# Cross attention with transposed scores less their maximum, and maxima and exponentials over two PSUM banks at once

## The chip, the cores and the metric

The kernel runs on all 8 cores of one Trainium2 chip. Each core works on its own 2 of the 16 sequences, with no traffic between cores. The metric is the device time in microseconds of the slowest core, the median over runs; lower is better. Everything is float32 except a causal mask and the last layer's quantised products.

## The reference

Six residual layers, each followed by a layer norm: self attention, cross attention, a routed feed forward layer ("lora" below), latent attention, cross attention again, and a quantised gated feed forward layer ("bit"). The change is in the two cross attentions only (T = 128 queries, 128 context keys, 32 heads of 8 dimensions, rotary angles from a position side input):

```python
q = (x @ Wq).reshape(b, n, 32, 8)
k, v = jnp.split(ctx @ Wkv, 2, axis=-1)
q = apply_axial_rope(q, pos_map)
k = apply_axial_rope(k, ctx_pos_map)
logits = jnp.einsum('bqhd,bkhd->bhqk', q, k) / np.sqrt(8)
w = jax.nn.softmax(logits, axis=-1)
attn = jnp.einsum('bhqk,bkhd->bqhd', w, v).reshape(b, n, 256)
return attn @ Wout + bout
```

## The kernel before

A core does 12 units, one for each layer and sequence: unit 2 is cross attention 0 on sequence 0, unit 3 the same on sequence 1, units 6 and 7 latent attention, units 8 and 9 cross attention 1, units 10 and 11 the bit layer. Each engine's program is written by walking one hand-written list, `SCHEDULE`, with a string of step names for each unit; `walk` calls each step's function for that engine in the order of the list. `>` in front of a name means that the step belongs to the next unit, `<` to the one before. Engines run their own list strictly in order and wait on named semaphores, so a step that waits holds everything written behind it on that engine.

A cross unit works on 8 groups of 4 heads. For each group:

- `S` (PE, L555): one product, 64 rows deep and 512 columns wide, writes scores with queries on the partitions. Its key operand `kdiag` holds the keys four times, each multiplied by a head mask (POOL, L1359, four instructions of 128x512 per unit).
- `R` and `M` (DVE, L1058 and L1066): the row maximum of each head, then scores less that maximum into `shifted`.
- `X` (ACT, L841): the exponential, 128x512.
- `PT` (PE, L564, then ACT, L850): four transposes of the probabilities and two copies out of PSUM.
- `PV` (PE, L588): four products with 32 output rows each, side by side in the array; a column of ones in `v_cross` gives the sum of probabilities.
- `PO` (ACT L858, PE L595, DVE L1101 and L1103): copy, transpose back, reciprocal, multiply.

Around them stand the projections: `q`, `qT` (projection, rotation by `rotate` on DVE at L1010 and L1016, the sum on POOL at L1340, transposes), `kx`, `kT` (the same for keys, L484, L1345, L490), `v` (L454), `oT` (L611), the output projection `y` (L633) and the layer norm `stats`, `var` (DVE), `rs` (POOL, L1374, written in the step `var`), `xn` (DVE, L1130). A step `prep` in units 2 and 3 multiplies weights of the latent layer (L646, L651), and `ternary` in units 7 to 9 rounds the bit layer's weights on DVE (L1083, L1085, L1087, 128x2048 each). Scores of two groups are in flight in banks 0 and 1, transposed probabilities in banks 2 and 3, outputs in banks 4 and 5; `front` (bank 6) serves the projections, `back` (bank 7) the rest. Weights come by DMA from SP's queue, those of cross attention 1 with all others at the start.

## Time and profile before

| | us |
|---|---|
| median of 3 runs | 260.51 (259.2 to 261.03) |
| the profiled execution | 257.71 |
| its span on the slowest core (core 6) | 255.6 |
| spans of the 8 cores | 251.2 to 255.6 |

| engine | busy us | share of the span |
|---|---|---|
| PE, products and transposes | 215.6 | 84% |
| PE, weight loads | 145.3 | 57% |
| DVE | 174.2 | 68% |
| ACT | 120.5 | 47% |
| POOL | 68.4 | 27% |

A matmul record's end is modelled and matmuls are pipelined, so a busy PE is not PE at its full rate. A float32 product leaves two records in the trace, a transpose one. A windows row gives the busy time and (instructions) of PE, PE weight loads, DVE, ACT and POOL, in that order. "Idle before" is what an engine waited in front of an instruction, and for whom. PEclk is the granted clock of TensorE, where 1.00 is 2.4 GHz and 0.50 is 1.2 GHz.

### The profile page before, as it was taken

Reading aid. Unit: us, or ns where it says so; the run is one execution under the profiler, and the core shown is the slowest. Engines: PE = TensorE matmul, PEld = TensorE weight load, DVE = VectorE, ACT = ScalarE, POOL = GpSimd, SP = SyncE. Lnnn points to the kernel's source line nnn. Section 1 sums busy time; section 2 is a strip of 40 time slices with the busy share of each in tenths; the row PEclk is TensorE's granted clock in tenths of the full one; section 3 lists DMA queues with packets and bytes.
Section 4 is the critical chain, followed back from the end, with each engine's and each line's share of the span. In section 5 each row is a group of like instructions: output and inputs, shape, how many; then the busy total and the mean of one; then the engine's idle time right before and its main releaser. Section 6 shows DMA issues by size and latency. Waiting matters only on the chain.

```text
span 255.6 us, 4323 instructions; the slowest of 8 cores (251.2 to 255.6 us)
## 1 busy us (share of the span) xinstructions
PE 215.6 (84%) x1448; PEld 145.3 (57%) x1448; DVE 174.2 (68%) x450; ACT 120.5 (47%) x289; POOL 68.4 (27%) x91
## 2 busy tenths in 40 slices
PE   8489997898999899888898899989898899683662
PEld 8134454465645458767786789878574355351131
DVE  0296465685668862684488665797898857769983
ACT  2045444347665574676323253334345465644450
POOL 3044017216201000501473033465317300012111
PEclk9999997999999999999999999999999979979555
DMA  5689999200040019300000000000005000000001
GB/s 97 185 188 320 329 277 319 95 0 0 3 164 0 4 67 268 162 0 3 0 1 4 0 0 3 0 3 0 0 0 190 0 0 3 0 0 3 1 0 41
DMA packets 9365, 17.43 MB, mean 68 GB/s; under 512 B 4256, under 2 KB 6560, under 8 KB 8320
## 3 DMA queue, kind: packets, MB, share of 16 engines
q1 hardware_dynamic: 9344, 17.16, 22.4%
...
HBM read 16.89 MB, written 0.26 MB: 67 GB/s over the span
## 4 chain that ended last, share of the span: by engine, by line
PE 53%; DVE 23%; issue 9%; ACT 6%; POOL 5%; DMA 3%; SPq 0%; POOLq 0%; DVEq 0%; ACTq 0%
PE bank L555 10%; PE bank L564 7%; PE bank L588 6%; DVE row_max L1058 3%; PE bank L728 3%; PE bank L520 3%; PE bank L524 3%; DVE shifted L1066 3%; DMA w_self<-in_self_qkv 3%; PE bank L633 2%; PE bank L693 2%; POOL kdiag L1359 2%; PE bank L463 2%; DVE xs L1130 2%; PE bank L583 2%
## 5 line engine op out<-in xcount | busy, mean ns | idle before, releaser
L1058 DVE TENSOR_REDUCE row_max<-bank 128x4 f32<-128x512 f32 x48 | 32.8, 684 | 12.0 <-PE bank L555 10.6
L841 ACT ACTIVATE probs<-shifted 128x512 f32<-128x512 f32 x48 | 30.3, 632 | 20.1 <-DVE shifted L1066 19.4
L1066 DVE TENSOR_TENSOR shifted<-bank,row_max 128x512 f32<-128x512 f32 x48 | 33.2, 691 | 4.2
L850 ACT COPY probsT<-bank 128x256 f32<-128x256 f32 x96 | 30.7, 370 | 5.4 <-PE bank L564 5.0
L564 PE MATMUL bank<-ident,probs 128*128 128x128 f32 x192 | 32.5, 294 | 0.0
L555 PE MATMUL bank<-kdiag,qkT 64*128 64x512 f32 x80 | 30.8, 640 | 0.8 <-DVE shifted L1066 0.6
L1374 POOL TENSOR_TENSOR rs<-var,minus_half 128x1 f32<-128x1 f32 x12 | 6.6, 548 | 88.5 <-DVE var L1126 88.5
L564 PEld LDWEIGHTS bank<-ident,probs 128*128 128x128 f32 x192 | 22.1, 148 | 9.1 <-issue 7.1
L858 ACT COPY ov_sb<-bank 128x128 f32<-128x128 f32 x40 | 10.6, 265 | 25.3 <-PE bank L588 24.6
L588 PE MATMUL bank<-probsT,v_cross 128*32 128x128 f32 x256 | 17.0, 300 | 5.9 <-ACT probsT L850 5.1
L1359 POOL TENSOR_TENSOR kdiag<-qkT,cross_mask 128x512 f32<-128x512 f32 x16 | 17.2, 1106 | 3.2 <-ACT qkT L809 3.2
L1101 DVE RECIPROCAL rec<-bank 128x4 f32<-128x4 f32 x48 | 8.5, 176 | 13.7 <-PE bank L595 12.6
L588 PEld LDWEIGHTS bank<-probsT,v_cross 128*32 128x32 f32 x256 | 7.6, 112 | 13.1 <-issue 7.0
L1391 POOL TENSOR_TENSOR kdiag<-kdiag 128x512 f32<-128x512 f32 x8 | 10.6, 1324 | 14.4 <-DVE kdiag L1053 7.3
L555 PEld LDWEIGHTS bank<-kdiag,qkT 64*128 64x128 f32 x80 | 8.6, 184 | 8.1 <-issue 4.6
L1103 DVE TENSOR_TENSOR o_sb<-bank,rec 128x32 f32<-128x32 f32 (+2 forms) x48 | 11.3, 235 | 1.7
L595 PE MATMUL bank<-ident,ov_sb 128*128 128x128 f32 x40 | 12.2, 305 | 0.0
L1345 POOL TENSOR_TENSOR qk<-rot_a,rot_b 128x256 f32<-128x256 f32 x4 | 3.8, 952 | 25.3 <-DVE rot_b L1016 25.3
L595 PEld LDWEIGHTS bank<-ident,ov_sb 128*128 128x128 f32 x40 | 5.9, 148 | 7.6 <-issue 6.1
L1130 DVE TENSOR_SCALAR xs<-z,mv,rs 128x256 f32<-128x256 f32 x12 | 7.0, 586 | 4.6 <-POOL rs L1374 4.6
L520 PE MATMUL bank<-qcT,w_cat 128*128 128x128 f32 x64 | 8.8, 281 | 1.4 <-issue 0.9
L693 PE MATMUL bank<-xT,w_lora_w 128*128 128x128 f32 x64 | 9.8, 275 | 0.0
...
## 6 DMA issues: line engine op xcount, KB each, us to landing
...
```

The costliest lines, as they stand in the source:

```text
L520: mm = pe.matmul(front[:, j * T:(j + 1) * T], w_cat[:, HG * g + j, 0:128], qcT[:, s, :], start=True, stop=True)
L555: mm = pe.matmul(sbank[:, :], qkT[rows, s, g * 2 // ph.groups, :], keys.rearrange("p h t -> p (h t)"), start=not ph.causal, stop=True)
L564: mm = pe.transpose(pT_bank[j // 2][:, j % 2 * T:(j % 2 + 1) * T], probs[:, g % 2, j, :], ident[:, :])
L588: mm = pe.matmul(pv_bank[g % 2][OVW * j:OVW * (j + 1), 0:T], v[:, s, h * step:h * step + OVW], probsT[:, g % 2, j, :], start=True, stop=True)
L595: pe.transpose(pv_bank[g % 2][:, T:2 * T], ov_sb[:, g % 2, :], ident[:, :]).then_inc(sem["po_ps"], 1)
L693: pe.matmul(bank[q][:, f * T:(f + 1) * T], w["lora_w1"][:, c, cols], xT[:, s, c, :], start=(f == 0 and c == 0), stop=False, skip_group_che ...
L841: nc.scalar.activation(probs[:, g % 2, :, :], shifted[:, g % 2, :, :], ACT.Exp, scale=float(ph.scale)).then_inc(sem["p_exp"], 1)
L850: nc.scalar.copy(probsT[:, g % 2, 2 * j:2 * j + 2, :].rearrange("p h t -> p (h t)"), pT_bank[j][:, 0:2 * T]).then_inc(sem["pT_sb"], 1)
L1058: V.tensor_reduce(row_max[:, g % 2, :], s_bank[g % 2][:, :].rearrange("p (h t) -> p h t", h=HG), AX_X, ALU.max).then_inc(sem["row_max"], 1)
L1066: V.tensor_tensor(shifted[:, g % 2, :, :], s_bank[g % 2][:, :].rearrange("p (h t) -> p h t", h=HG), bc(row_max[:, g % 2, :], 2, T), ALU.su ...
L1130: V.tensor_scalar(xs[:, (ph.index + 1) % 2, s, :], z[:, s, :], mv[:, s, 0:1], rs[:, s, :], ALU.subtract, ALU.mult).then_inc(sem["xn_ready" ...
L1359: P.tensor_tensor(kdiag[:, s, HG * g:HG * (g + 1), :], bc(qkT[:, s, 2 + chunk, :], 1, HG), bc(mask, 2, T), ALU.mult).then_inc(sem["k_diag" ...
```

## The change

The cross units are rebuilt. The scores are first made as before, but 16 heads at a time: `S_quad` issues four products of 32 rows each, into the four banks 0 to 3, which are now one tensor `scores`. `row_max_cross` takes the negated maximum over two banks in one instruction (1024 elements) and writes it beside the queries, into every second column of a widened query tile `qx`; the keys' tile `kx` has ones in those places. `E_step` transposes the widened queries (PE), copies them (ACT) and multiplies them by head masks (POOL, two 128x512 instructions) into `qdiag`. `C_step` then makes the scores a second time, transposed and with the maximum already taken off: two products of 64 rows and 512 columns into two banks. `X_cross` takes the exponential of both banks in one instruction, straight from PSUM into what `PV` reads. `PV_cross` makes the outputs, already transposed, and the sums, by a second set of products with ones; `N_step` divides, on 128x128. The steps `M`, `PT`, `PO` and `oT` are gone from the cross units, and `kE` (four transposes and a copy of the widened keys) is new. The lists of units 1, 2, 3, 7, 8, 9 and 10 are rewritten, and cross attention 1's weights use the tiles of cross attention 0's, so their DMA waits for that layer's end.

```diff
-    "X1 PT0 <PO3 S2 S3 <oT0 R2 >kx M2 PV0 <y <stats X2 <var <xn PT1 >kT R3 >v M3 >xT PO0 PV1 X3 PT2 >q PO1 PV2 PT3 "
-    "PO2 PV3 >qT PO3 >S0 >S1 >R0 >M0 oT0 >X0 >R1 y stats >M1",
+    "X1 PT0 <PO3 S2 S3 <oT0 R2 >kx M2 PV0 <y <stats X2 <var <xn PT1 >kT R3 M3 >kE >v >xT PO0 PV1 X3 PT2 >q PO1 PV2 "
+    "PT3 PO2 PV3 >qT >S0 PO3 >R0 oT0 >R1 y >S1 >E0 stats var >R2 xn >>kx >R3 >>kT",
+    "C0 X0 E1 C1 PV0 PV1 X1 >kE >v C2 >xT PV2 PV3 X2 C3 N0 >q PV4 PV5 X3 prep0 >qT PV6 PV7 N1 >S0 prep1 >R0 y stats "
+    "var >R1 xn >S1 >E0 >R2 >R3 prep2",
+    "C0 X0 E1 C1 PV0 PV1 X1 >xT C2 PV2 PV3 >ru0 X2 >ru1 C3 N0 PV4 PV5 >ru2 X3 prep3 PV6 >ru3 PV7 >ru4 prep4 N1 >zT "
+    "prep5 >spread",
...
+    "X1 >kx PT0 <oT1 <ternary2 ternary3 S2 R2 M2 ternary4 >kT <y <stats <var PV0 <xn >kE >v X2 PT1 S3 R3 M3 >xT PV1 "
+    "X3 PT2 >q PV2 PT3 >qT PV3 >S0 oT0 >R0 oT1 >R1 y >S1 >E0 stats var >R2 xn >>kx >R3 >ternary5 >>kT",
+    "C0 X0 E1 C1 PV0 PV1 X1 >kE >v ternary6 C2 >xT PV2 PV3 X2 C3 N0 >q PV4 PV5 X3 >qT ternary7 PV6 PV7 N1 >S0 >R0 y "
+    "stats var >R1 xn >S1 >E0 >R2 >R3",
...
+                def S_quad(s, i, ph=ph):
...
+                    for r in range(QG):
+                        rows = slice(32 * r, 32 * r + 32)
+                        keys = kdc[s][rows, HG * i:HG * i + HG, :]
+                        mm = pe.matmul(bank[r][:, :], qkT[rows, s, i, :], keys.rearrange("p h t -> p (h t)"),
+                                       start=True, stop=True)
...
+                def C_step(s, p, ph=ph):
...
+                    for h in range(2):
+                        rows = slice(64 * h, 64 * h + 64)
+                        mm = pe.matmul(bank[2 * (p % 2) + h][:, :], kTx[s][rows, p, :],
+                                       qdiag[s][rows, p, :, :].rearrange("p j t -> p (j t)"), start=True, stop=True)
...
+                    for j in range(HG):
+                        c0 = PAD + 32 * (16 * i + 4 * j + r) - 8 * r
+                        pe.matmul(o_bank[32 * j:32 * j + 32, 0:T], v_pad[:, s, c0:c0 + 32], turned[:, g % 2, j, :],
+                                  start=(r == 0), stop=(r == QG - 1), skip_group_check=True)
+                    for j in range(HG):
+                        mm = pe.matmul(o_bank[32 * j:32 * j + 32, T:2 * T], ones_pad[:, PAD - 8 * r:PAD - 8 * r + 32],
+                                       turned[:, g % 2, j, :], start=False, stop=(r == QG - 1),
+                                       skip_group_check=True)
...
+                    nc.scalar.activation(turned[:, :, :, :].rearrange("p b j t -> p (b j t)"),
+                                         scores[:, 2 * (p % 2):2 * (p % 2) + 2, :].rearrange("p b t -> p (b t)"),
+                                         ACT.Exp, scale=float(ph.scale)).then_inc(sem["pair_exp"], 1)
...
+                def row_max_cross(s, p, ph=ph):
...
+                    V.tensor_reduce(to, scores[:, 2 * (p % 2):2 * (p % 2) + 2, :].rearrange("p b (h t) -> p b h t", h=HG),
+                                    AX_X, ALU.max, negate=True).then_inc(sem["pair_max"], 1)
+
+                def N_step(s, i, ph=ph):
+
+                    dve.wait_ge(sem["pair_pv"], ph.at("pair_pv", s, 2 * i + 1))
+                    V.reciprocal(den_rec[:, :], pv_bank[i][:, T:2 * T]).then_inc(sem["den_rec"], 1)
+                    dve.wait_ge(sem["den_rec"], ph.at("den_rec", s, i))
+                    V.tensor_tensor(oT[:, s, i, :], pv_bank[i][:, 0:T], den_rec[:, :], ALU.mult).then_inc(sem["o_T"], 1)
...
+                def E_step(s, i, ph=ph):
+
+                    pool.wait_ge(sem["mT_sb"], ph.at("mT_sb", s, i))
+                    for p in (2 * i, 2 * i + 1):
+                        P.tensor_tensor(qdiag[s][:, p, :, :], bc(qTx[s][:, p, :], 1, HG),
+                                        bc(cross_mask[:, HG:2 * HG], 2, T), ALU.mult).then_inc(sem["q_diag"], 1)
```

Place one, PE at the passage from unit 1 (self attention, sequence 1) to unit 2. Before, the first scores (`kdiag`, `qkT`) are followed by the output projection and at once by transposes of probabilities (`ident`, `probs`) and more scores:

```order
L555 MATMUL bank<-kdiag,qkT 128x512 x2
L611 MATMUL bank<-ident,o_sb 128x128 x2
L633 MATMUL bank<-w_self,oT 128x256 x2
L484 MATMUL bank<-w_cross_kv,ctxT 128x256
L564 MATMUL bank<-ident,probs 128x128 x4
L555 MATMUL bank<-kdiag,qkT 128x512 x2
L646 MATMUL bank<-raw,w_lora_w 128x64 x8
L588 MATMUL bank<-probsT,v_cross 32x128 x4
```

Now, with L533 the quad, L546 the transposes of widened queries, L500 and L506 the next sequence's `kx` and `kT`, L562 the second scores:

```order
L533 MATMUL scores<-kdiag,qkT 128x512 x4
L688 MATMUL bank<-ident,ov_sb 128x128
L702 MATMUL bank<-ident,o_sb 128x128 x2
L730 MATMUL bank<-w_self,oT 128x256 x2
L533 MATMUL scores<-kdiag,qkT 128x512 x4
L546 MATMUL bank<-ident,rot_a 128x128 x2
L500 MATMUL bank<-w_cross_kv,ctxT 128x256
L506 MATMUL bank<-ident,qk 128x128 x2
L562 MATMUL scores<-kdiag 128x512 x2
```

Between the first scores and the first product that an exponential can use there are now two quads, and the next sequence's key projection and transposes stand ahead of L562. The passage from unit 7 to unit 8 has the same order, with eight transposes and an eight-chunk output projection in place of L702 and L730.

Place two, POOL at the same passage, in the kernel now (L1481 query sum, L1472 residual plus bias, L1496 the masks of `E0`, L1525 `rs`, L1486 and L1487 the ones and zeros, L1489 key sum, L1510 key masks):

```order
L1481 TENSOR_TENSOR rot_a<-rot_a,rot_b 128x256
L1472 TENSOR_TENSOR xb<-xs,w_cross_bo 128x256
L1496 TENSOR_TENSOR kdiag<-kdiag,cross_mask 128x512 x2
L1525 TENSOR_TENSOR rs<-var,minus_half 128x1
L1486 MEMSET qk 128x256
L1487 MEMSET rot_a 128x256
L1489 TENSOR_TENSOR qk<-qk,rot_b 128x256
L1510 TENSOR_TENSOR kdiag<-qkT,cross_mask 128x512 x2
```

The same stretch before:

```order
L1340 TENSOR_TENSOR qk<-rot_a,rot_b 128x256
L1331 TENSOR_TENSOR xb<-xs,w_cross_bo 128x256
L1345 TENSOR_TENSOR qk<-rot_a,rot_b 128x256
L1374 TENSOR_TENSOR rs<-var,minus_half 128x1
L1359 TENSOR_TENSOR kdiag<-qkT,cross_mask 128x512 x4
```

The query masks now stand ahead of `rs`, and `rs` ahead of the next keys' sum.

Place three, DVE at the same passage, in the kernel now (L1189 the maxima, L1253 residual sum, L1268 `xn`, L1134 and L1139 the next keys' rotation):

```order
L1189 TENSOR_REDUCE rot_a<-scores 128x2x4 x2
L1253 TENSOR_TENSOR z<-bank,xb 128x256
L1257 BN_STATS stat<-z 128x6
L1261 COPY spare<-stat 128x1
L1262 BN_AGGR mv<-stat 128x2
L1264 TENSOR_SCALAR var<-mv 128x1
L1189 TENSOR_REDUCE rot_a<-scores 128x2x4
L1268 TENSOR_SCALAR xs<-z,mv,rs 128x256
L1134 TENSOR_TENSOR qk<-bank,cos_x 128x256
L1139 TENSOR_TENSOR rot_b<-bank,sin_x 128x8x16 x2
L1189 TENSOR_REDUCE rot_a<-scores 128x2x4
```

The last of the four maxima stands behind `xn` and the rotation.

## Rows read from the trace of the kernel before

**Rows 1.** Windows by stage: length, busy (instructions) per engine, PEclk, DMA share, GB/s.

```profile
48.00:97.00 49.00, 44.93 (x345) 26.30 (x345) 34.93 (x107) 29.25 (x81) 7.88 (x10) 1.00 0.12 39
97.00:182.10 85.10, 76.77 (x568) 67.52 (x566) 58.88 (x132) 37.17 (x76) 31.94 (x36) 1.00 0.09 29
182.10:228.80 46.70, 40.96 (x287) 23.41 (x286) 35.92 (x93) 25.37 (x72) 9.25 (x11) 0.93 0.08 26
```

**Rows 2.** Timeline, marks: start, length, engine, line, operation, tiles, count, idle before.

```profile
47.80 0.79 PE L555 MATMUL bank<-kdiag,qkT 64*128 64x512 f32 x2 [0.18 <-issue]
...
96.97 0.61 PE L693 MATMUL bank<-xT,w_lora_w 128*128 128x128 f32 x4
...
182.06 1.13 PE L555 MATMUL bank<-kdiag,qkT 64*128 64x512 f32 x4
...
229.13 0.60 PE L754 MATMUL bank<-w_self,xqT 128*128 128x512 bf16 x2
```

**Rows 3.** Lines by form, attention: busy us, mean ns, idle before and releaser.

```profile
L1066 DVE TENSOR_TENSOR shifted<-bank,row_max 128x512 f32<-128x512 f32 x48 | 33.2, 691 | 4.2
...
L1058 DVE TENSOR_REDUCE row_max<-bank 128x4 f32<-128x512 f32 x48 | 32.8, 684 | 12.0 <-PE bank L555 10.6 <-PE bank L550 1.3
...
L555 PE MATMUL bank<-kdiag,qkT 64*128 64x512 f32 x80 | 30.8, 640 | 0.8 <-DVE shifted L1066 0.6 <-issue 0.2
...
L850 ACT COPY probsT<-bank 128x256 f32<-128x256 f32 x96 | 30.7, 370 | 5.4 <-PE bank L564 5.0
...
L841 ACT ACTIVATE probs<-shifted 128x512 f32<-128x512 f32 x48 | 30.3, 632 | 20.1 <-DVE shifted L1066 19.4
...
L1359 POOL TENSOR_TENSOR kdiag<-qkT,cross_mask 128x512 f32<-128x512 f32 x16 | 17.2, 1106 | 3.2 <-ACT qkT L809 3.2
...
L1101 DVE RECIPROCAL rec<-bank 128x4 f32<-128x4 f32 x48 | 8.5, 176 | 13.7 <-PE bank L595 12.6 <-PE bank L583 0.9
```

**Rows 4.** Timeline, PE alone: scores of two groups, PO, PV, PT, then queries.

```profile
64.33 1.13 PE L555 MATMUL bank<-kdiag,qkT 64*128 64x512 f32 x4
65.39 0.33 PE L595 MATMUL bank<-ident,ov_sb 128*128 128x128 f32 x1
65.65 0.43 PE L588 MATMUL bank<-probsT,v_cross 128*32 128x128 f32 x8
66.00 0.66 PE L564 MATMUL bank<-ident,probs 128*128 128x128 f32 x4
66.50 0.38 PE L474 MATMUL bank<-ident,qk 128*128 128x128 f32 x2
```

**Rows 5.** Lines by form: nearest relatives of the new operations.

```profile
L1215 DVE TENSOR_REDUCE q<-kdiag 128x1 f32<-128x1024 f32 x2 | 2.4, 1214 | 0.0
...
L863 ACT COPY oT<-bank 128x512 f32<-128x512 f32 x4 | 2.3, 585 | 4.2 <-PE bank L611 4.2
...
L1010 DVE TENSOR_TENSOR rot_a<-bank,cos_x 128x256 f32<-128x256 f32 x8 | 3.4, 421 | 5.4 <-PE bank L467 3.9 <-PE bank L484 1.5
...
L1374 POOL TENSOR_TENSOR rs<-var,minus_half 128x1 f32<-128x1 f32 x12 | 6.6, 548 | 88.5 <-DVE var L1126 88.5
```

**Rows 6.** Timeline: latent output projection, key masks beside a ternary step, query sum.

```profile
169.73 3.62 PE L633 MATMUL bank<-w_vo,oT 128*128 128x256 f32 x16
...
170.38 5.01 POOL L1359 TENSOR_TENSOR kdiag<-qkT,cross_mask 128x512 f32<-128x512 f32 x4 [0.98 <-ACT qkT L809]
...
171.80 1.70 DVE L1085 TENSOR_SCALAR raw<-raw 128x2048 f32<-128x2048 f32 x1
...
180.05 0.72 POOL L1340 TENSOR_TENSOR qk<-rot_a,rot_b 128x256 f32<-128x256 f32 x1 [4.15 <-DVE rot_b L1016]
```

**Rows 7.** Windows: PE and its clock on either side of two falls.

```profile
204.90:208.30 3.40, 3.39 (x25) 2.21 (x25) 2.28 (x7) 2.18 (x6) 0.00 (x0) 0.50 0.00 0
...
222.00:225.40 3.40, 1.59 (x18) 1.02 (x18) 3.19 (x11) 2.41 (x7) 0.72 (x1) 1.00 0.00 0
...
225.40:228.80 3.40, 3.36 (x24) 1.90 (x24) 1.66 (x10) 1.46 (x6) 0.00 (x0) 0.50 0.00 0
```

207 lines of the change are left out of this document (156 added, 51 removed), and 19 rows, old and new, of the table SCHEDULE.

## The prediction

> **What bounds the kernel now.** I read the windows by stage first. The layers lie one behind the other, so only the two cross stages and what touches them can change: the first runs from the first cross scores at 47.80 us to the lora layer's first product at 96.97, the second from 182.06 to the bit layer's first product at 229.13 [rows 2]. They last 49.2 and 47.1 us. The reader should see that PE is busy 44.9 of 49.0 us in the first and 41.0 of 46.7 in the second, with DVE at 34.9 and 35.9 [rows 1]: PE sets the pace, and a chain across the engines fills the rest. The groups by line show that chain: the exponential waited 19.4 us in all for the shifted scores, the row maximum 10.6 for the scores [rows 3]. The timeline shows PE's true pace by the distances between starts, which the modelled ends hide: scores of two groups 1.06 us, PO 0.26, PV 0.35, PT 0.50 [rows 4].
>
> **PE's work.** A group of four heads costs 0.53 + 0.50 + 0.35 + 0.26 = 1.64 us, eight of them 13.1 per unit. New, per unit: a quad has four products in four row groups. The pair of 64-row products took no longer between starts than one of its pair is modelled to take (1.06 against 1.13, [rows 4]), so a quad costs between 1.06 and 2.12 us; I take 1.06, nearest to the pair that is seen overlapping. Two quads are 2.1, four C pairs 4.2. PV now has two sets of four side by side: 0.35 each at most with a changeover behind it, so 0.5 to 0.7, taken as 0.6, eight times 4.8. Eight small transposes for E and kE at 0.12 are 1.0. Sum 12.1: one us less per unit, 4 in all. That is little.
>
> **DVE, ACT, POOL.** DVE drops 8 x (0.69 + 0.68 + 0.18 + 0.19) = 13.9 per unit [rows 3] and takes 4 maxima at 1.21 (the 1024-element maximum [rows 5]; at most two of 0.68) and two divisions. A reciprocal of 128 columns is not in the trace: at least a one-pass operation, 0.28, at most some 0.9 by the slope from small ones around 0.176 [rows 3]; I take 0.3. Sum 6.1. ACT drops 8 x (0.63 + 0.74 + 0.27) = 13.1. An exponential over two banks lies between 0.63 plus another 512 columns (0.43 by the slope from 0.370 to 0.585 [rows 3, 5]) and twice 0.63; 1.05 taken, four of them and the copies give 5.5. POOL goes from four masks of 1.04 to six and two memsets (0.3 each, between nothing and the 0.72 of a sum of that width [rows 6]), 4.2 to 6.9. So DVE and ACT stop mattering inside a unit, which then runs at PE's pace. The longer zero fill at the start (2096 columns for 640, some 1.5 us) is hidden behind the first weights' DMA. The late load of cross attention 1's weights lies behind the bit weights on SP's queue, in a stage of 85 us whose DMA share is 0.09 [rows 1], and is first used at its end; free. `prep5` now stands right before the lora layer, and the bit weights that SP sends after it must land before that layer's ACT step reads them; I count no wait there, without a row that shows the slack.
>
> **The passages.** What was pipelined in small groups is now one chain from a unit's first quad to its first C. Each hop between engines costs some 0.05.
>
> Unit 1 to 2: quad 1.06, two maxima 2.44, second quad 1.06, transposes 0.44, copy 0.37, two masks on POOL 2.08, then `rs` 0.55 (it stands behind the masks), `xn` 0.41, the next keys' rotation 0.90 (0.42 and two of some 0.24), their sum 0.72, kT 0.44, and only then C0: with twelve hops **11.1 us**. PE has about 5 us of work in it. C1 would wait anyway, for the last maximum, which DVE does behind that rotation; so without kT the passage would be some 1.5 shorter, not four.
>
> Unit 2 to 3: quad, `prep1` 1.85, y 0.95, z, statistics and variance 1.3, the second maximum 1.22 behind them, quad 1.06, transposes, copy, mask 1.85: **9.7**.
>
> Unit 7 to 8: as the first, but the latent output goes between the quads: eight transposes in two halves with their copies 2.4 and its projection 3.6 [rows 6] in place of the two maxima: **14.7**.
>
> Unit 8 to 9: **8.4** (as 2 to 3 with no `prep1`, and N1 before y).
>
> **Inside the units**, from C0 to the next quad. Unit 2: C 4.2, E1 0.25, PV 4.8, kE 0.45, v 0.35, xT 0.3, q 0.9, `prep0` 1.85, qT 0.3 make 13.4; v waits for kE's copy, and the third mask pair for POOL, 1.3 more: 14.7. Unit 3: the same without kE, v and q, with three preps and routing, 14.2, plus 1.0 since the routing exponential stands before X2 on ACT, plus 0.4: 15.6. Unit 8: 11.6 of work and 2.5 of waits: v, the new masks behind the next keys' masks on POOL, and the query sum before qT. There `ternary` works against POOL: four key masks took 5.01 us rather than 4.16 with a 1.70 us ternary step beside them [rows 6]. 14.1. Unit 9: 9.7, and 0.4 for the bit layer's transposes.
>
> The Trainium skill, "SBUF — State Buffer", section "SBUF: two separate sides", says that a two-port DVE operation and a GpSimd one exclude each other for the whole instruction; by that rule, the trace agrees, two ternary steps next to the masks cost unit 8 up to 2.6 us where I count some 1.8.
>
> **Sum.** First stage: 0.3 for kE ahead of it + 11.1 + 14.7 + 9.7 + 15.6 = 51.4 against 49.2, plus 2.2. Second: 14.7 + 14.1 + 8.4 + 10.1 = 47.3 against 47.1, plus 0.2. The clock: in a stretch with PE busy 1.59 of 3.4 us the grant then fell from 1.00 to 0.50, that is from 2.4 to 1.2 GHz, for the next 3.4 us, and another 3.4 us ran at 0.50 before that [rows 7]. The two long passages hold such quiet stretches, and 8 to 9 perhaps; that is about one fall more than before. A fall costs at most 1.7, nothing if PE waits anyway: 1.2 taken. Total 2.2 + 0.2 + 1.2 = 3.6 us. The profiled execution took 257.71 and the median is 260.51; 261.3 by the first is **264.1 by the median**, slower by 1.4%.
>
> **Rivals.**
>
> The units' saving comes through (faster). If PE waits no more than before, only its work counts: 4 x 1.0 us less, 256.5, and perhaps 2 more from the lighter DVE and ACT, 254.5. It decides in the passages into units 2 and 8: they must be some 3 us shorter each, 8 and 11.7, than I make them. For it: ACT's and DVE's long waits [rows 3] belong to the removed steps. Against: POOL's order, `rs` behind the masks, which the program fixes.
>
> No difference: the passages as I say, but no further clock fall and no contention in unit 8: 3.6 less 1.2 less 1.0, 261.9.
>
> The quads don't overlap fourfold (much slower): eight quads at 1.06 more, all on the chain, 272.6. For it: only two row groups at a time are seen [rows 4]; against: four column groups are. The Trainium skill, "TensorE: Matmul & The Clock Gate", "Part 3: Packing small matmuls", has measured 3.07 times for four row groups; four products of 1.06 would then take 1.38, an estimate from that page, and add 2.6 us. No row of before shows which.
>
> **Chances.** Forecast 0.38; the saving comes through 0.32; no difference 0.18; quads not fourfold 0.08; the rest 0.04, mostly a slow reciprocal (eight of them, four before a projection, up to 2.4). A measurement of this kernel can tell about 1% from nothing. Faster by over 1% (below 257.9) 0.32, within 1% 0.27, slower (above 263.1) 0.41. The range, 254.5 to 269, reaches to the second case's end and above the forecast by one or two more falls; the forecast's own is 261 to 268.
>
> **What would show it.** From the first L533 to the first L562 of units 2, 3, 8, 9: 11.1, 9.7 (to 10), 14.7, 8.4. Four L533 records of a pass starting together and a quad of 1.06. L1189 at 1.21, L1195 at 0.3, L952 at 1.05. H0 2 us later, the bit layer's first product 2 to 4 later. Wrong would be: the first C product less than 8 us behind the quad in unit 2, an interior that waits for masks or exponentials, or a wait on ACT for the bit weights.

## The result and the profile after

| | us | ratio to before |
|---|---|---|
| changed kernel, median of 4 | 275.69 (274.92 to 286.63) | 1.0585 [1.0493, 1.0677] |
| kernel before, median of 4 | 259.86 (258.09 to 261.03) | |
| changed kernel again, beside the experiments on the order | 273.77 (273.40 to 276.13) | 1.058 [1.0507, 1.0654] |

The change makes the kernel slower by 5.9%, 15.8 us. I had forecast 264.1, slower by 1.4%, and a range up to 269: the sign was right, the size was outside the range. In some executions of every kernel, the one before included, some cores, of one die or of both, showed a lower granted clock from about the latent layer on, mostly 0.81 where the others had 1.00; such cores and executions are left out of the readings by stage and of the ratios, and the medians and ranges of times hold all executions.

All stages are read core by core, from the starts of the same marks as in [rows 2]: the first cross scores, the lora layer's first product, the second cross scores, the bit layer's first product. The medians over the eight cores of the profiled executions:

| stage | before | after | difference |
|---|---|---|---|
| start and self attention | 45.7 | 47.4 | +1.7 |
| first cross stage | 49.2 | 55.5 | +6.3 |
| lora and latent | 85.1 | 86.4 (up to 89.7) | +1.3 |
| second cross stage | 46.7 | 52.6 | +5.9 |
| bit layer | 26.5 | 26.5 | 0 |

The differences add up to 15.3 us before rounding. The time is that of the slowest core, so it need not agree with a sum of medians: the two profiled executions took 274.92 and 257.71 us, 17.2 apart.

The windows of the changed kernel on its slowest core (5, span 273.1 us), in the columns of [rows 1], are cut at the first quad and the first C product of units 2 and 3, at the lora layer, at the same marks of units 8 and 9, and at the bit layer:

```profile
48.60:60.23 11.63, 5.54 (x29) 2.42 (x30) 7.54 (x15) 0.74 (x2) 3.81 (x6) 0.95 0.00 1
60.23:77.13 16.90, 16.23 (x177) 9.26 (x176) 2.07 (x5) 6.82 (x11) 5.49 (x6) 0.83 0.00 1
77.13:89.19 12.06, 8.72 (x51) 4.43 (x47) 7.43 (x12) 0.96 (x2) 1.90 (x3) 0.74 0.25 87
89.19:104.33 15.14, 13.98 (x185) 7.70 (x184) 6.53 (x28) 7.31 (x13) 3.29 (x4) 0.98 0.01 3
104.33:194.00 89.67, 79.25 (x571) 69.70 (x569) 57.64 (x131) 38.08 (x78) 29.00 (x36) 0.98 0.14 47
194.00:208.81 14.81, 8.60 (x47) 5.20 (x47) 8.20 (x16) 1.54 (x3) 3.80 (x6) 0.90 0.23 80
208.81:224.80 15.99, 13.69 (x161) 7.06 (x160) 5.92 (x8) 6.34 (x10) 7.41 (x6) 0.88 0.00 1
224.80:234.27 9.47, 4.98 (x27) 1.80 (x23) 7.21 (x12) 0.37 (x1) 1.64 (x3) 0.76 0.00 0
234.27:246.66 12.39, 11.75 (x149) 5.71 (x149) 4.77 (x13) 4.78 (x7) 3.67 (x4) 0.77 0.01 3
246.66:273.10 26.44, 12.76 (x54) 5.95 (x54) 20.59 (x52) 9.04 (x14) 5.01 (x6) 0.63 0.03 10
```

The reader should see two things. PE is busy for 5.54 of 11.63, 8.72 of 12.06, 8.60 of 14.81 and 4.98 of 9.47 us in the four passages, and for most of the four interiors. And PEclk, which stood at 1.00 in the whole first cross stage before [rows 1], is now 0.95, 0.83, 0.74 and 0.98 there, and 0.90, 0.88, 0.76 and 0.77 in the second. The engines the change relieved are relieved: over the whole span DVE went from 174.2 to 151.8 us busy and ACT from 120.5 to 95.7, which is 56% and 35% of the span. Their operations still stand in the chains of the passages, below.

The prices of the new operations, lines by form of the same execution (busy us, mean ns, idle before and releaser; answers to [rows 3, 5]):

```profile
L562 PE MATMUL scores<-kdiag 64*128 64x512 f32 x64 | 23.7, 827 | 1.6 <-POOL kdiag L1496 1.6
...
L1189 DVE TENSOR_REDUCE rot_a<-scores 128x8 f32<-128x1024 f32 x16 | 19.1, 1216 | 4.3 <-PE scores L533 4.3
...
L1496 POOL TENSOR_TENSOR kdiag<-kdiag,cross_mask 128x512 f32<-128x512 f32 x16 | 16.3, 1038 | 30.0 <-ACT kdiag L915 30.0
...
L533 PE MATMUL scores<-kdiag,qkT 32*128 32x512 f32 x64 | 11.0, 763 | 6.0 <-DVE rot_a L1189 5.4 <-ACT qkT L901 0.7
...
L952 ACT ACTIVATE probs<-scores 128x1024 f32<-128x1024 f32 x8 | 8.2, 1023 | 6.4 <-PE scores L562 6.3
...
L1195 DVE RECIPROCAL den_rec<-bank 128x128 f32<-128x128 f32 x8 | 7.7, 957 | 31.3 <-PE bank L580 31.3
...
L577 PE MATMUL bank<-probsT,v_pad 128*32 128x128 f32 x128 | 7.3, 306 | 0.8 <-ACT probsT L952 0.8
```

And where PE waits, from its timeline (start, length, idle before and releaser): the passage into unit 2 whole, then the marks of the one into unit 3, the keys of unit 9 and the queries of unit 9.

```profile
48.60 1.14 PE L533 MATMUL scores<-kdiag,qkT 32*128 32x512 f32 x8 [0.67 <-ACT qkT L901]
...
52.79 1.14 PE L533 MATMUL scores<-kdiag,qkT 32*128 32x512 f32 x8 [0.23 <-DVE rot_a L1189]
53.87 0.44 PE L546 MATMUL bank<-ident,rot_a 128*128 128x128 f32 x2
54.14 0.60 PE L500 MATMUL bank<-w_cross_kv,ctxT 128*128 128x256 f32 x2
59.60 0.70 PE L506 MATMUL bank<-ident,qk 128*128 128x128 f32 x2 [4.86 <-POOL qk L1489]
60.23 1.23 PE L562 MATMUL scores<-kdiag 64*128 64x512 f32 x2
...
80.97 1.10 PE L730 MATMUL bank<-w_cross_o,oT 128*128 128x256 f32 x4 [0.77 <-ACT w_cat L991]
...
84.64 2.09 PE L533 MATMUL scores<-kdiag,qkT 32*128 32x512 f32 x8 [2.57 <-DVE rot_a L1189]
...
86.66 0.69 PE L546 MATMUL bank<-ident,rot_a 128*128 128x128 f32 x2
...
87.28 1.98 PE L748 MATMUL bank<-raw 128*64 128x256 f32 x8
...
208.18 0.70 PE L506 MATMUL bank<-ident,qk 128*128 128x128 f32 x2 [4.86 <-POOL qk L1489]
...
223.36 0.50 PE L490 MATMUL bank<-ident,rot_a 128*128 128x128 f32 x2 [1.62 <-POOL rot_a L1481]
```

What follows a quad starts 1.08 us behind it at full clock (at 84.64 is one at half, 2.02 from start to start). The 4.86 us wait is that of kT for the next keys' sum on POOL, ahead of C0. The 2.57 us wait is that of the second quad for the second maximum, which stands behind the output projection's addition and statistics on DVE.

### The profile page after: what moved, and what is told of

It is laid out like the page before. It is cut to its first block, busy times and chain, and to the rows that moved or that the text cites. A ratio compares the mean times of both kernels' runs of the same rounds, so it can differ in the third digit from the quotient of the medians.

```text
span 273.1 us, 4323 instructions; the slowest of 8 cores (266.4 to 273.1 us)
## 1 busy us (share of the span) xinstructions
PE 214.1 (78%) x1632; PEld 140.0 (51%) x1632; DVE 151.8 (56%) x354; ACT 95.7 (35%) x185; POOL 79.3 (29%) x109
## 4 chain that ended last, share of the span: by engine, by line
PE 51%; DVE 20%; issue 8%; DMA 8%; ACT 6%; POOL 5%; SPq 1%; POOLq 0%; DVEq 0%; ACTq 0%
PE scores L562 8%; DMA raw<-in_bit_out 5%; PE scores L533 4%; PE bank L577 3%; PE bank L613 3%; PE bank L617 3%; DMA w_self<-in_self_qkv 2%; PE scores L648 2%; PE bank L580 2%; PE bank L730 2%; PE bank L478 2%; POOL kdiag L1496 2%; PE bank L748 2%; PE scores L790 2%; PE bank L546 2%
## 5 line engine op out<-in xcount | busy, mean ns | idle before, releaser
L1525 POOL TENSOR_TENSOR rs<-var,minus_half 128x1 f32<-128x1 f32 x12 | 6.6, 548 | 63.7 <-DVE var L1264 63.7
L1496 POOL TENSOR_TENSOR kdiag<-kdiag,cross_mask 128x512 f32<-128x512 f32 x16 | 16.3, 1038 | 30.0 <-ACT kdiag L915 30.0
L562 PE MATMUL scores<-kdiag 64*128 64x512 f32 x64 | 23.7, 827 | 1.6 <-POOL kdiag L1496 1.6
L1189 DVE TENSOR_REDUCE rot_a<-scores 128x8 f32<-128x1024 f32 x16 | 19.1, 1216 | 4.3 <-PE scores L533 4.3
L533 PE MATMUL scores<-kdiag,qkT 32*128 32x512 f32 x64 | 11.0, 763 | 6.0 <-DVE rot_a L1189 5.4
L1542 POOL TENSOR_TENSOR kdiag<-kdiag 128x512 f32<-128x512 f32 x8 | 10.6, 1326 | 14.4 <-DVE kdiag L1176 7.3
L1181 DVE TENSOR_REDUCE row_max<-scores 128x4 f32<-128x512 f32 x16 | 11.0, 684 | 5.8 <-PE scores L643 3.1
L963 ACT ACTIVATE probs<-shifted 128x512 f32<-128x512 f32 x16 | 10.1, 631 | 10.9 <-DVE shifted L1204 10.0
L972 ACT COPY probsT<-scores 128x256 f32<-128x256 f32 x32 | 10.2, 372 | 5.5 <-PE scores L657 5.4
L1204 DVE TENSOR_TENSOR shifted<-scores,row_max 128x512 f32<-128x512 f32 x16 | 11.0, 690 | 1.2
L1268 DVE TENSOR_SCALAR xs<-z,mv,rs 128x256 f32<-128x256 f32 x12 | 7.0, 585 | 8.1 <-POOL rs L1525 8.1
L790 PE MATMUL scores<-xT,w_lora_w 128*128 128x128 f32 x64 | 11.0, 301 | 0.0
L1481 POOL TENSOR_TENSOR rot_a<-rot_a,rot_b 128x256 f32<-128x256 f32 x4 | 3.9, 965 | 24.5 <-DVE rot_b L1139 24.5
L506 PE MATMUL bank<-ident,qk 128*128 128x128 f32 x8 | 2.4, 393 | 10.9 <-POOL qk L1489 10.9
L1510 POOL TENSOR_TENSOR kdiag<-qkT,cross_mask 128x512 f32<-128x512 f32 x8 | 9.2, 1176 | 3.5 <-ACT qkT L906 3.5
L657 PE MATMUL scores<-ident,probs 128*128 128x128 f32 x64 | 10.2, 282 | 0.0
## 6 DMA issues: line engine op xcount, KB each, us to landing
w_lora_w<-in_lat_q SPq DMA_DIRECT2D x1, 1024.0 KB, 13.6
```

Of the source, the lines that this page charges most:

```text
L533: mm = pe.matmul(bank[r][:, :], qkT[rows, s, i, :], keys.rearrange("p h t -> p (h t)"), start=True, stop=True)
L562: mm = pe.matmul(bank[2 * (p % 2) + h][:, :], kTx[s][rows, p, :], qdiag[s][rows, p, :, :].rearrange("p j t -> p (j t)"), start=True, stop= ...
L657: mm = pe.transpose(pT_bank[j // 2][:, j % 2 * T:(j % 2 + 1) * T], probs[:, g % 2, j, :], ident[:, :])
L790: pe.matmul(bank[q][:, f * T:(f + 1) * T], w["lora_w1"][:, c, cols], xT[:, s, c, :], start=(f == 0 and c == 0), stop=False, skip_group_che ...
L972: nc.scalar.copy(probsT[:, g % 2, 2 * j:2 * j + 2, :].rearrange("p h t -> p (h t)"), pT_bank[j][:, 0:2 * T]).then_inc(sem["pT_sb"], 1)
L1181: V.tensor_reduce(row_max[:, g % 2, :], s_bank[g % 2][:, :].rearrange("p (h t) -> p h t", h=HG), AX_X, ALU.max).then_inc(sem["row_max"], 1)
```

## The experiments

All edits are to the changed kernel's table of steps unless said otherwise. Each time stands against the kernel before on the same chip. The changed kernel itself ran beside three of them:

> The changed kernel itself, on the same chip as the three others, so that they can be set against it directly. If chips differ little: 274 to 277 us, stages of 55.5 and 52.6 us by the median of the cores.

Measured: 273.77 us (273.40 to 276.13), stages 55.3 and 52.4, so chips differ little.

### The bit weights

Here is what ACT did at the absolute values of the bit weights in the changed kernel, core 5:

```profile
115.17 0.30 ACT L1008 ACTIVATE expd<-logit,r 128x8 f32<-128x8 f32 x1 [0.51 <-DVE r L1284]
...
119.34 1.91 ACT L1001 ACTIVATE w_self<-raw 128x2048 bf16<-128x2048 f32 x1 [3.78 <-DMA raw<-in_bit_out]
```

It waited 3.78 us for the third weight. Before the change the same instruction began right behind the routing exponential. The eight cores differ: where the wait is about 1 us or less, the two layers take 86.25 us; with waits of 2.08 and 3.06 us they take 86.60 and 87.58, so some 1.7 us of it are slack; with 3.63 and 3.78 they take 89.5 and 89.7, since a fall of the clock comes on top.

```diff
-    ">xT C2 PV2 PV3 >ru0 X2 >ru1 C3 N0 PV4 PV5 >ru2 X3 prep3 PV6 >ru3 PV7 >ru4 prep4 N1 >zT "
-    "prep5 >spread",
+    "prep3 >xT C2 PV2 PV3 prep4 >ru0 X2 >ru1 C3 N0 PV4 PV5 prep5 >ru2 X3 PV6 >ru3 PV7 >ru4 "
+    "N1 >zT >spread",
```

> Edit: in unit 3 the last three preparation products (prep3, prep4, prep5) stand some 3, 6 and 3 us earlier in the order, so that SP may send the three bit weight loads, which wait for all six, near 98 us instead of 104.5. Nothing is left out. Theory A (the loads arrive too late for ACT's absolute values, which waited 3.78 us for the last of them, and nothing else hides that wait): the wait at the L1001 step is gone, the lora layer becomes some 4 us shorter, the time falls from 275.7 to about 271.5. Theory B (the wait is cover for something else, such as the transfers taking longer when they start inside the cross stage, or the same microseconds being lost at the query products of the latent layer): under 1 us of gain.

Measured: 276.3 us (274.4 to 277.4), ratio 1.0662 [1.0554, 1.077]. The wait is gone, and the two layers took 86.2 to 86.3 us on all eight cores. But the interior of unit 3 went from 15.05 to 16.8 on all of them, since on ACT the copy of the last preparation product now stood ahead of X3. On core 0 ACT waits 2.19 us for that product, so X3 begins 3.7 us behind X2 instead of at once (at 99.30 us against 95.62), and the last value products wait 1.61 us for it. The gain of theory A came and was paid back one stage earlier; the time tells nothing.

The memory of the second weight is free two preparation steps earlier than that of the others. So it can be sent first, at no cost for TensorE:

```diff
-            sp.wait_ge(prep_sb, PREPS)
-            for name in BIT_RAW:
-                sp.dma_start(w[name], ins[name]).then_inc(bit_raw_in, 16)
+            for i, preps in ((1, 4), (0, PREPS), (2, PREPS)):
+                sp.wait_ge(prep_sb, preps)
+                sp.dma_start(w[BIT_RAW[i]], ins[BIT_RAW[i]]).then_inc(bit_in[i], 16)
...
-                    if i == 0:
-                        act.wait_ge(bit_raw_in, 16 * len(BIT_RAW))
+                    act.wait_ge(bit_in[i], 16)
```

> Edit to the changed kernel: the bit weights are awaited tile by tile. The load of the second (bit_val), whose memory is free after prep3, is sent then, the first and third after prep5 as before, and ACT's absolute value of a tile waits for that tile alone. TensorE's order is untouched. Theory A (the wait for the third load is a pure loss where it exceeds about 1 us): ACT no longer waits 3 us or more on any core, the lora and latent stages are 86.25 us on all eight cores, where two to four cores of the changed kernel had 87.1 to 89.7, and the time falls by about 1.5 to 2, to 272, since those cores are often the slowest. Theory B (the loads are simply slow, whichever is sent first): waits of over 1 us stay.

Measured: no wait for a bit weight on any core, and 86.24 to 86.27 us for the two layers on the six cores left to read. Unit 3 stayed at 15.0. The time is open: 282.88 us (273.02 to 288.49) over all executions, and 273.0 in the one that is left. So this wait is worth 0 to 3.4 us, by core.

### The clock

Here are the changed kernel's windows on either side of two falls, core 5: the end of the passage into unit 2 and the interior behind it, then the same for unit 8.

```profile
54.14:59.14 5.00, 0.60 (x4) 0.19 (x2) 2.86 (x6) 0.37 (x1) 3.40 (x6) 1.00 0.00 0
59.14:65.97 6.83, 6.37 (x36) 2.64 (x40) 0.72 (x1) 2.65 (x4) 4.48 (x5) 0.50 0.00 0
201.38:205.92 4.54, 1.95 (x13) 0.78 (x12) 2.38 (x6) 0.37 (x1) 2.54 (x4) 1.00 0.69 232
205.92:212.74 6.82, 4.56 (x12) 1.62 (x12) 5.57 (x7) 1.66 (x3) 4.63 (x6) 0.50 0.05 19
```

PE was busy 0.60 of 5.00 us at 1.00, which is 2.4 GHz, and the next 6.83 ran at 0.50, 1.2 GHz, in which PE was busy 6.37. In unit 2 nearly all of the fall lands not on the wait but on the C and PV products behind it. In unit 8 it comes earlier: its first 2.3 us lie on the end of the wait, which lasts until 208.18, and the rest on the products. The test fills the wait with products nobody reads:

```diff
+                def busy(s, k, ph=ph):
+                    for _ in range(FILL[k]):
+                        pe.matmul(pv_bank[1][:, 0:T], ones[:, :], ones[:, :], start=True, stop=True)
...
+FILL = (14, 7, 14, 7)
-    ... xn >>kx >R3 >>kT",
+    ... xn >>kx busy0 >R3 >>kT",
```

and so in the passage into unit 8. In the passages into units 3 and 9 stand 7 products each, behind the output projection.

> Edit: TensorE gets products of a matrix of ones, whose results nobody reads, where it waited in the four passages: 14 behind the next keys' product (units 1 to 2 and 7 to 8, some 3.6 us of a 4.86 us wait) and 7 behind the output projection (2 to 3 and 8 to 9, some 1.8 of a 2.57 us wait). Nothing is left out. Theory A (the granted clock falls because TensorE did little in these passages; each of them is followed by some 6.9 us at 0.5, in which the C products start 2.0 us apart instead of 1.06): the falls behind the four passages go away or halve, unit 2's interior goes from 16.9 to about 14.5, and the time falls by 6 to 9 us, to 267 to 270. Theory B (the falls come from something else, or the halved stretches were waiting anyway): under 2 us of gain, or a loss where the added products reach past the wait.

Measured: 278.02 us (268.74 to 283.76) over all executions, and 268.7 in the one that is left, inside theory A's 267 to 270. The windows say it better. First cross stage, core 1:

```profile
46.79:58.24 11.45, 8.47 (x57) 5.71 (x57) 7.55 (x15) 0.74 (x2) 3.82 (x6) 1.00 0.01 1
58.24:72.48 14.24, 13.57 (x177) 8.33 (x177) 2.07 (x5) 6.82 (x11) 5.45 (x6) 1.00 0.00 1
72.48:83.08 10.60, 8.26 (x64) 5.58 (x60) 6.96 (x12) 1.47 (x3) 1.64 (x3) 1.00 0.27 100
83.08:97.91 14.83, 13.67 (x183) 7.50 (x184) 7.00 (x29) 6.79 (x13) 3.56 (x4) 1.00 0.01 2
```

and second, core 7 but for the interior of unit 8, which core 1 had without a fall:

```profile
187.51:202.14 14.63, 11.54 (x75) 8.49 (x74) 8.01 (x16) 1.54 (x3) 3.81 (x6) 1.00 0.28 82
...
217.83:226.10 8.27, 5.34 (x40) 3.23 (x37) 6.96 (x12) 0.37 (x1) 1.64 (x3) 1.00 0.00 0
...
226.10:235.94 9.84, 9.14 (x148) 4.77 (x148) 5.01 (x13) 4.77 (x7) 3.67 (x4) 1.00 0.01 2
```

```profile
198.78:212.96 14.18, 11.88 (x162) 6.57 (x161) 6.11 (x8) 6.33 (x10) 7.60 (x6) 1.00 0.00 1
```

PEclk is 1.00 in all eight. The kernel's own instructions, with the filling inside the waits for POOL and DVE, give 11.45, 14.24, 10.60 and 14.83 us, 51.1 in all, where the changed kernel's cores have a median of 55.5; and 14.63, 14.18, 8.27 and 9.84, 46.9 in all, against 52.6. So the falls cost 4.4 and 5.7 us, and theory A holds. Five of the eight cores took 51.1 in the first stage; the other three had one or two falls of 3.4 us and took 52.7 to 54.0. The 46.9 of the second stage is put together from two cores: each of the four cores left to read there still had 3.4 to 13.7 us at 0.50, and they took 48.4 to 52.8. The filling is not needed to see what a fall costs: beside the experiments on the order, core 0 of the changed kernel had 6.8 us at 0.50 in the first stage, the seven others 13.6 or 13.7, and it took 53.6 us against 55.2 to 55.5.

> Edit: as with 14 and 7 products of ones in the passages, but 7 and 4 (some 1.8 and 1.0 us of products in waits of 4.86 and 2.57 us). Nothing is left out. What is open is whether half of the filling is enough. Theory A (any sizable filling keeps the clock up): on undisturbed cores the stages come out near the sums of the fully filled kernel, 51.1 and about 47 us, the passages at 11.45, 10.6, 14.6 and 8.3. Theory B (the filling has to take most of the wait): the falls behind at least the two long passages stay, and the stages stay near 55.5 and 52.6 us.

Measured: 271.65 us (268.9 to 277.9), ratio 1.048 [1.0386, 1.0573]. Stages 54.3 and 49.3 by the median of the cores, between none and full. At least 3.4 us at 0.50 stayed in unit 2 on all eight cores and in unit 8 too; around the passage into unit 3 six had 3.4 us instead of 6.8 and two none; in the passage into unit 9 and the unit behind it four had none. So the falls shrink with the filling, place by place, and neither theory holds everywhere: B in the long passages, A for half of the cores in the last.

### The reciprocal

```diff
-                    V.reciprocal(den_rec[:, :], pv_bank[i][:, T:2 * T])
+                    V.reciprocal(den_rec[:, 0:8], pv_bank[i][:, T:T + 8])
...
-                    V.tensor_tensor(oT[:, s, i, :], pv_bank[i][:, 0:T], den_rec[:, :], ALU.mult)
+                    V.tensor_tensor(oT[:, s, i, :], pv_bank[i][:, 0:T], den_rec[:, 0:1].to_broadcast([128, T]), ALU.mult)
```

> Edit: the eight reciprocals of 128 columns are taken of 8 columns only, and the multiplication behind them takes one of these, so the attention outputs are scaled wrongly; this prices the reciprocal. Theory A (a reciprocal of 128 columns costs 0.96 us and four of eight stand on the chain to an output projection or a max): the eight fall from 0.957 to about 0.2 each, and the time by 2 to 3 us, to about 273. Theory B (they lie beside PE's work and behind the other waits): under 1 us.

The one line, after the edit:

```profile
L1195 DVE RECIPROCAL den_rec<-bank 128x8 f32<-128x8 f32 x8 | 1.7, 206 | 32.6 <-PE bank L580 32.6
```

Measured: 0.206 us for 8 columns against 0.957 for 128, so 6.3 ns for a column. But the marks hardly move: the passage into unit 9 went from 9.47 to 9.23, the others are the same to 0.05 (11.63, 12.06, 14.82), and so are the interiors where the clock stood alike. Its time, 287.64 us (283.62 to 287.76), says nothing, since no execution is left to compare. My theory A was wrong: 6 us of DVE time saved were worth 0.24 us. Only the projection in the passage into unit 9 waits for the last reciprocal; in the one into unit 3 it waits for `prep1`'s copy anyway, 0.77 us in the row at 80.97 above.

### The order in the passages

The first try moved the maxima and the second quad ahead of the projection, but also the whole chain of the next keys behind C1:

> Edit: the order in the passages. Between units 2 and 3 and 8 and 9 the second maximum, the second quad and the transposes of its queries come ahead of the output projection and its statistics; between 1 and 2 and 7 and 8 the next keys' product, rotation and transposes move from ahead of C0 to behind C1. Nothing is left out, the same instructions run. Theory A (the chains through the first C product are what costs: C0 waited 4.86 us for the next keys' sum and the second quad 2.57 for the second maximum behind the statistics): the passages shrink from 11.6, 12.1, 14.8 and 9.5 us to about 7.5, 7, 11 and 7, the falls of the clock shrink with them, and the time falls by 10 or more, to about 264. Theory B (what is moved only comes to wait inside the units, at the quads or the value product, since POOL has seven long instructions a unit): the interiors grow by as much, and the gain is under 4 us.

Measured: 272.96 us (269.3 to 276.9), ratio 1.0431 [1.0271, 1.059]. The passages did shrink, to 7.28, 8.72 and 10.47, and the one into unit 9 not, at 10.76. But the interiors grew, of unit 2 to 17.15 at PEclk 1.00, and of unit 8 to 19.2 with 3.4 us of it at 0.50. Three rows from core 0 say why, two of PE in unit 2 and one of POOL in unit 8:

```profile
53.73 1.13 PE L562 MATMUL scores<-kdiag 64*128 64x512 f32 x4 [1.58 <-POOL kdiag L1498]
...
59.57 0.51 PE L506 MATMUL bank<-ident,qk 128*128 128x128 f32 x2 [1.65 <-POOL qk L1491]
```

```profile
196.71 1.70 POOL L1491 TENSOR_TENSOR qk<-qk,rot_b 128x256 f32<-128x256 f32 x1
```

C0 comes 7.28 us behind the first quad. Then kT of unit 3 waits 1.65 us more for the keys' sum, which stands behind E1's masks on POOL. In unit 8 the same sum also took 1.70 us instead of 0.74, beside a ternary step on DVE. Both theories were half right: the two long passages came out as theory A has them, and what was moved waits inside the units, as theory B has it. The second order keeps the keys' product and rotation where TensorE and DVE are idle, and moves only kT and kE; it takes both last maxima ahead of the rotation, and the output projection's statistics behind the maxima:

```diff
-    "PT3 PO2 PV3 >qT >S0 PO3 >R0 oT0 >R1 y >S1 >E0 stats var >R2 xn >>kx >R3 >>kT",
+    "PT3 PO2 PV3 >qT >S0 PO3 >R0 oT0 >R1 y >S1 >E0 stats var >R2 >R3 >>kx xn",
...
-    "C0 X0 E1 C1 PV0 PV1 X1 >kE >v C2 >xT PV2 PV3 X2 C3 N0 >q PV4 PV5 X3 prep0 >qT PV6 PV7 N1 >S0 prep1 >R0 y stats "
-    "var >R1 xn >S1 >E0 >R2 >R3 prep2",
+    "C0 X0 E1 C1 PV0 >kT PV1 X1 >kE C2 >v PV2 PV3 X2 >xT C3 N0 >q PV4 PV5 X3 prep0 >qT PV6 PV7 N1 >S0 prep1 >R0 >R1 >S1 "
+    ">E0 >R2 >R3 y stats var xn",
```

Units 7 and 8 change in the same way, three ternary steps move with them, and `prep2` goes behind C0 of unit 3. Two semaphore waits change too: the second reciprocal of a unit now waits for the first multiplication, and `prep2` waits on `z_ready` as the other preparation steps do.

> Edit: the order again, with the next keys' product and rotation back ahead of C0 on TensorE and VectorE, but the transposes kT and kE behind C0, the maxima of the second quad ahead of the output projection's statistics in units 2 and 8, prep2 behind the next C0, and the ternary steps of VectorE away from GpSimd's sums. Theory A: the passages stay near 7.3, 8, 10.5 and 7, and the interiors, 17.2 and 18 in the first reordered kernel with the clock at 1.00, go back to about 14.3; first stage about 46, second about 44, the whole about 10 us below the changed kernel, near 265. Theory B (GpSimd's seven long instructions a unit set the interiors): they stay at 17, and the time near 269 to 272.

Measured: 253.62 us (250.86 to 275.78), ratio **0.9748 [0.9658, 0.9839]**: faster than the kernel before. The windows of core 1, cut as above without the lora and latent layers:

```profile
46.26:53.54 7.28, 4.91 (x28) 2.11 (x28) 5.70 (x11) 0.74 (x2) 1.09 (x2) 1.00 0.01 2
53.54:67.61 14.07, 14.07 (x179) 8.58 (x179) 3.92 (x10) 6.62 (x11) 8.14 (x11) 1.00 0.00 1
67.61:74.43 6.82, 5.44 (x42) 3.33 (x38) 5.39 (x6) 0.96 (x2) 1.09 (x2) 1.00 0.28 103
74.43:90.27 15.84, 14.68 (x191) 7.98 (x191) 8.56 (x35) 7.30 (x13) 4.10 (x5) 1.00 0.06 24
176.61:187.08 10.47, 7.98 (x45) 4.89 (x45) 5.84 (x11) 1.54 (x3) 1.09 (x2) 1.00 0.16 38
187.08:200.27 13.19, 12.44 (x163) 6.82 (x163) 7.69 (x12) 6.13 (x10) 10.10 (x11) 1.00 0.16 61
200.27:207.09 6.82, 3.51 (x26) 1.47 (x23) 5.39 (x6) 0.37 (x1) 1.09 (x2) 1.00 0.00 0
207.09:217.06 9.97, 9.14 (x149) 4.78 (x149) 8.56 (x20) 4.77 (x7) 5.31 (x5) 1.00 0.01 3
```

7.28, 14.07, 6.82 and 15.84 are 44.0 us, and 10.47, 13.19, 6.82 and 9.97 are 40.5. In the interior of unit 2 PE is busy for all 14.07 us: this is the state in which it sets the pace, as I had assumed of the whole stage. PEclk is 1.00 throughout, with no product added; of the eight cores one had 3.4 us at 0.50 in the first stage, and five had 3.4 to 6.8 around the passage into unit 9, where PE is busy 3.51 of 6.82 us.

The gain went well beyond theory A's 265. That figure did not fit its own stages: 46 and 44 us are 18 less than 55.5 and 52.6, which gives some 257. The stages then came out at 44.0 and 41.6 by the median, 4.4 us less again. Against the changed kernel they are 22.5 us shorter together. At full clock the two kernels need 44.0 + 40.5 and 51.1 + 46.9 us, so 13.5 of the 22.5 are waits of the chains, and 9.0 are falls of the clock that went with them.

The two parts one by one:

> Edit to the changed kernel: of the second order, only the part in the passages into units 2 and 8 (the transposes kT and kE behind C0, both last maxima ahead of the rotation, two ternary steps later). Theory A (half of the gain is here): these passages 7.3 and 10.5 us instead of 11.6 and 14.8, interiors not above 14.3, no fall of the clock in them; the first stage near 50, the second near 46 to 47, the time near 264. Theory B (the two parts only help together, since a fall in either place spreads): under 5 us.

Measured: 269.89 us (262.33 to 272.55) over all executions, 262.3 and 263.5 in the two that are left, ratio 1.013 [1.0027, 1.0232]. Passages 7.28 and 10.47, interiors 14.07 and 14.10, stages 48.7 and 46.2 by the median: theory A, to 0.1 us in the passages.

> Edit to the changed kernel: only the other part, in the passages into units 3 and 9 (all four maxima and the second quad ahead of the output projection and its statistics, prep2 behind the next C0). Theory A: these passages near 6.9 us instead of 12.1 and 9.5, the interiors of units 3 and 9 at 15.8 and 10 to 11, the falls of the clock behind the long passages as in the changed kernel; first stage near 51, second near 49, the time near 266. Theory B: the falls from the long passages eat it, under 4 us.

Measured: 270.86 us (265.8 to 280.62) over all executions, 265.8 and 267.1 in the two that are left, ratio 1.0265 [1.0161, 1.037]. Passages 6.83 and 6.8 to 7.4, stages 51.2 and 48.1. Theory A again.

Against the changed kernel's 55.5 and 52.6 the first part takes 6.8 and 6.4 us off, the second 4.3 and 4.5; together they took 11.5 and 11.0 (44.0 and 41.6 by the medians). The parts add up to within 0.4 us. They don't lean on each other.

### The best version

> Edit: that second order, and products of ones in three of the passages: 4 behind the next keys' product twice, 5 ahead of the second quad in unit 8. Theory A (what waits are left still lower the clock, and filling them lifts it): the stages at full clock, 46 and 44 us, on most cores, and a time near 258 to 261, level with the kernel before. Theory B (falls stay, or come later): as the second order without them, 265.

Measured: 250.33 us (248.32 to 253.65), ratio **0.9631 [0.9552, 0.971]**. Stages 44.1 and 40.5; the falls in the passage into unit 9, seen on five cores without the products, are gone; two cores still had 3.4 us at 0.50 in the passage into unit 2. It came out well below theory A's 258 to 261, which was put down before the second order's own 253.62 was known. The interval overlaps that of the second order, so the stages show the gain of the added products, 1.1 us in the second, and the times alone do not.

> Edit to the second order with products of ones in three passages: the bit weights tile by tile, and in units 1 and 7 other work between the transposes kE and the value product that waits for their copy. Theory A: the lora and latent stages fall from 86.8 to about 85.3 us on all cores, the start by some 0.3, the time from 250.3 to about 248.5. Theory B (these waits were hidden): 250.

Measured: 251.9 us (248.87 to 260.42), ratio 0.9619 [0.9537, 0.97], 248.9 to 250.8 in the three executions that are left. No core waited for a bit weight, and the two layers took 85.81 to 85.83 us on the four cores left to read, against 86.24 and up. The value product's wait for kE's copy in unit 7 was thus worth 0.4, not the 0.9 I expected. The start did not shrink. The time is that of the version before it, within what was measured.

## Why the prediction missed

**The clean passages and interiors were nearly right, in part by errors that cancel.** Set against the full-clock windows of the filled kernel:

| | predicted | at full clock | changed kernel, median |
|---|---|---|---|
| into unit 2 | 11.1 | 11.45 | 11.6 |
| unit 2 | 14.7 | 14.2 | 16.7 |
| into unit 3 | 9.7 | 10.6 | 12.05 |
| unit 3 | 15.6 | 14.8 | 15.05 |
| into unit 8 | 14.7 | 14.6 | 14.8 |
| unit 8 | 14.1 | 14.2 | 16.0 |
| into unit 9 | 8.4 | 8.3 | 9.5 |
| unit 9 | 10.1 | 9.8 | 12.4 |
| both stages | 98.4 | 98.0 | 108.1 |

The passage into unit 3 was 0.9 short: its output projection waits for the copy of `prep1`, 0.77 us in the row at 80.97, and I had put that copy at nothing. Units 2 and 3 together were 1.3 long. The rest is within 0.4. The value products were priced at 4.8 us a unit and take 4.0 (two groups from 91.99 to 93.00 on core 5), so other terms of the interiors were too small by nearly as much; the total is closer than its parts. The direction rests on the right mechanism: at full clock the stages of before take 49.2 and 45.6 us, 3.2 less than the new ones, so the chains cost more than the saved work.

**The clock was the step that failed.** "The two long passages hold such quiet stretches, and 8 to 9 perhaps; that is about one fall more than before. A fall costs at most 1.7, nothing if PE waits anyway: 1.2 taken." The changed kernel's cores spent 13.7 us of the first cross stage and 13.7 to 17.1 of the second at 0.50; before it was none and 3.4 to 6.8 on most. Each of the four passages brought one, the one into unit 3 too, which I had not named. The first three lasted 6.8 us, not the 3.4 I took from [rows 7], and around the passage into unit 9 most cores spent 10.2 us at 0.50. Cost: 4.4 and 5.7, less the 1.1 that falls cost before (46.7 by the median, 45.6 on the core without one), so 9.0 us where I took 1.2. This is over half of the whole difference.

The sum also mixed two states of the clock. My 47.3 for the second stage is counted at full clock, and I set it against 47.1 of before, which holds 6.8 us at 0.50 on that core. Against the 45.6 of the core without a fall it is plus 1.7, not plus 0.2.

**The bit weights.** "I count no wait there, without a row that shows the slack." There was a wait, of 3.8 us on the slowest core; it had some 1.7 us of slack, and with the fall behind it made that core 3.4 us later. I had not bounded it, and should have: `prep5` moved to the end of unit 3, and three loads of 1 MB were sent right behind it.

**What I left out.** kE also stands in unit 7: four transposes and a 0.67 us wait of the value product for their copy, together 1.1 us, the whole difference of the lora and latent layers on the cores without the DMA's wait (86.25 against 85.1). Moving the value product away from that wait gave 0.4 of it back. The start grew by about 1 us on cores whose clock stood, where I took 0.3. It is kE here too, not the longer zero fill. On core 2, which had no fall in either kernel, the keys' product of unit 2 starts at 34.33 us before and at 34.32 after, so nothing had been lost until then. The value product behind it starts at 37.91 before and at 39.23 after:

```profile
37.90 0.66 PE L514 MATMUL bank<-ident,qk 128*128 128x128 f32 x4 [0.74 <-ACT qkT L906]
39.23 0.70 PE L469 MATMUL bank<-w_cross_kv,ctxT 128*128 128x256 f32 x2 [0.67 <-ACT kdiag L911]
```

Of these 1.3 us, 0.9 are left at the first cross scores (45.02 and 45.95). The rest of the median's 1.7 in the start is clock: six cores had 3.4 to 10.2 us at 0.50 there, four had 3.4 before. No run shows whether the change brought these.

The sum by its own terms, in medians over the cores: the clean stages +3.2 (51.1 against 49.2 and 46.9 against 45.6), the clock +9.0, lora and latent +1.3, the start +1.7, together 15.2, of 15.3 read and 15.8 timed. The clean stages were taken as 2.1 and measured 3.2, the clock as 1.2 and measured 9.0, and the other two terms, 3.0 us, stood at nothing but for the 0.3 of kE.

**The other prices.** The maximum 1.216 (1.21 taken), the exponential 1.023 (1.05), masks 1.038 (1.04): as said. A PV group came to about 0.5 between starts, where I took 0.6. The reciprocal was 0.957, three times the 0.3 taken and just above my upper bound of 0.9, and harmless. The Trainium skill, "VectorE: DVE Perf Modes", section "First, the fixed hardware budget", says that a reciprocal is an iterative division that repeats a step eight times. The trace agrees that it is no one-pass operation: 6.3 ns a column, against 1.0 ns from a `TENSOR_TENSOR` of 128 columns (0.29 us) to one of 256 (0.42 us). That is about six passes; no run here shows the count of eight. The rival of a slow reciprocal, up to 2.4 us, falls with the experiment: 0.24 us.

**The rivals.** The quads did overlap fourfold: 1.07 us for four products, the same as for a pair of 64 rows, [rows 4], so that rival falls. The Trainium skill, "TensorE: Matmul & The Clock Gate", "Part 3: Packing small matmuls", names 3.07 times for four row groups. From that I had estimated 1.38 us; the measurement, 1.07, decides. "No difference" assumed no further fall of the clock, and falls with it. The contention in unit 8 came where I had put it, at the query sum:

```profile
221.50 1.21 DVE L1223 TENSOR_SCALAR raw<-raw 128x2048 f32<-128x2048 f32 x1
```

```profile
221.66 1.64 POOL L1481 TENSOR_TENSOR rot_a<-rot_a,rot_b 128x256 f32<-128x256 f32 x1 [7.21 <-DVE rot_b L1139]
```

The query sum took 1.64 us, 0.72 alone, under a ternary step that ran to 222.71, and qT waited 1.62 for it. The rule of the Trainium skill that I had weighed, "SBUF — State Buffer", section "SBUF: two separate sides", agrees: 0.72 behind the ternary step's end would be 223.43, and the sum's row ends at 223.30. The masks of before bear it out by half only: they lost 0.85 us beside a ternary step of 1.70 [rows 6].

"The units' saving comes through" fell for this order, and its threshold was too easy: "they must be some 3 us shorter each, 8 and 11.7". With the long passages at 7.3 and 10.5, and the others as they were, the kernel was still 1.3% slower than before; with all four shortened, and the same instructions, it was 2.5% faster. And I wrote that without kT the passage "would be some 1.5 shorter, not four", since C1 would wait for the last maximum behind the rotation. It is 4.2 shorter once that maximum stands ahead of the rotation: I had priced one instruction's move with the rest of the order held fixed. Of the signs of being wrong that I had named, one came: the wait on ACT for the bit weights.
